# Attention and experts in one block, with the first expert tiles between attention's last pairs

## What was changed

The second and third block become one. `Pr_long` and `Pr_short` are cut to the widths that are used, which makes room for both row buffers during attention; the space of attention's other tiles is used again by the experts' tiles. In the last iteration GpSimd gathers tiles 0 and 1 at pair 2 and tiles 2 and 3 at pair 6. TensorE turns the rows of tiles 0 and 1 after the frame of pair 5, multiplies tile 0 by gate and up after that of pair 6 and tile 1 after that of pair 7, ahead of attention's last sum. ScalarE loads the table of the gate curve after pair 5's frame. The reciprocal of the norms, of 128 values per partition, is done in two parts, 44 in the step of the guard and 84 in the next. The attention code moves, unchanged, behind the definitions of the experts' functions; this is left out below.

```diff
+NORMS_FIRST = 44
...
-        xs_first = sb("xs_first", [P, D])
+        xs = [sb(f"xs{u}", [P, D]) for u in range(ROW_BUFS)]
+        xs_first = xs[0]
+        gate_table = sb("gate_table", [P, 1])
...
-            Pr_long = [sb(f"Pr_long{i}", [P, 2, S], where=ph) for i in range(LONG_PR)]
-            Pr_short = [sb(f"Pr_short{i}", [P, 2, S // 2], where=ph) for i in range(SHORT_PR)]
+            Pr_long = [sb(f"Pr_long{i}", [P, 2, (long_q(i) + 1) * P], where=ph) for i in range(LONG_PR)]
+            Pr_short = [sb(f"Pr_short{i}", [P, 2, (short_q(i) + 1) * P], where=ph) for i in range(SHORT_PR)]
...
-            def run_pairs(eng, ahead, frame):
+            def run_pairs(eng, ahead, frame, behind=lambda p: None):
...
                 for p in range(NP):
                     frame(NIT - 1, p)
+                    behind(p)
...
                     def first_rows(it, p):
                         if p == 1:
                             tokens_of_slots()
-                            pool.indirect_dma_start(xs_first[:], None, xn_dram, bass.IndirectOffsetOnAxis(
-                                slot_tokens[:, 0:1], 0)).then_inc(xs_loaded[0], 16)
+                        if p == 2:
+                            experts_pool(pool, (0, 1))
+                        if p == NP - 2:
+                            experts_pool(pool, (2, 3))
...
+                def experts_pool(pool, begin=()):
+                    if begin:
+                        for n in begin:
+                            rows_in(n)
+                        return
...
-                    for n in range(1, AHEAD):
+                    for n in range(ROW_BUFS + 2, AHEAD):
                         rows_in(n)
...
+                def first_rows_turned(pe):
                     pe.wait_ge(ew_loaded, 64 * E)
+                    pe.wait_ge(long_exped, credited(NIT - 1, 2 * NP, 2 * NP - 1))
                     turn_rows(0, 0)
                     turn_rows(0, 1)
-                    load = expert_loader(pe)
-                    gate_and_up(0, 0, load(0))
+
+                def experts_pe(pe, load):
+                    pe.wait_ge(short_exped, credited(NIT - 1, 2 * NP, 2 * NP - 1))
+                    pe.wait_ge(unit_out, credited(NIT - 1, UNITS, UNITS - 1))
+                    turn_rows(0, 2)
+                    turn_act(0, 0)
+                    pe.wait_ge(o_out, credited(NIT - 1, NP, NP))
...
-                    run_steps(pe, step, load)
+                    run_steps(pe, step, load, begun=True)
...
# tensor
+                    def behind(p):
+                        if p == NP - 3:
+                            first_rows_turned(pe)
+                        if p == NP - 2:
+                            first.append(load(0))
+                            gate_and_up(0, 0, first[0])
+
-                    run_pairs(pe, 4, frame)
+                    run_pairs(pe, 4, frame, behind)
+                    gate_and_up(0, 1, first[0])
                     pe.wait_ge(o_out, credited(NIT - 1, NP, NP - 1))
                     sum_rows(NP - 1).then_inc(pv_done, 1)
+                    experts_pe(pe, load)
...
# scalar
+                    def behind(p):
+                        if p == NP - 3:
+                            nc.scalar.activation(gate_table[:], ident[:, 0:1], GLU)
+                        if p == NP - 2:
+                            first_rows_out(act)      # rows_out(0, 0), rows_out(0, 1)
+
-                    run_pairs(act, 4, frame)
+                    run_pairs(act, 4, frame, behind)
+                    gate_curve(0, 0)
                     act.wait_ge(pv_done, credited(NIT - 1, NP, NP))
...
# vector, output() of tile 0
+                    if m == 0:
+                        nc.vector.wait_ge(pv_done, credited(NIT - 1, NP, NP))
...
# vector, norms(); the squares of d1 move into its first step as well
-                        if part == 2:
                             dve.wait_ge(guarded, i + 1)
-                            nc.vector.reciprocal(norm[:, i, :], norm[:, i, :]).then_inc(inverted, 1)
+                            head = norm[:, i, 0:NORMS_FIRST]
+                            nc.vector.reciprocal(head, head)
+                        if part == 2:
+                            rest = norm[:, i, NORMS_FIRST:]
+                            nc.vector.reciprocal(rest, rest).then_inc(inverted, 1)
```

More of the change, by code:

```diff
@@ L837, in run_pairs @@
                     frame(NIT - 1, p)
-            with nc.Block(no_gpsimd_drain=True) as block:
+                    behind(p)
+            ph.close()
+            xsT = [sb(f"xsT{u}", [P, HC, P], where=ph) for u in range(2)]
+            hid = [sb(f"hid{u}", [P, 2 * I], where=ph) for u in range(2)]
+            glu = [sb(f"glu{u}", [P, I], where=ph) for u in range(2)]
+            up = [sb(f"up{u}", [P, I], where=ph) for u in range(2)]
+            act_in = [sb(f"act_in{u}", [P, I], where=ph) for u in range(2)]
@@ new lines, in build @@
+            act_T = [sb(f"act_T{u}", [P, HC, P], where=ph) for u in range(2)]
+            ys = [sb(f"ys{u}", [P, D], where=ph) for u in range(ROW_BUFS)]
+            norm = sb("norm", [P, NIT, NORMS], where=ph)
+            sq = sb("sq", [P, QT * 2 * DH], where=ph)
+            d1e = sb("d1e", [P, NIT, QT, 2], where=ph)
+            xr = [sb(f"xr{c}", [P, CT, D], where=ph) for c in range(NCH)]
+            OnT = [sb(f"OnT{u}", [P, CT, HC, P], where=ph) for u in range(2)]
+            silu_table = sb("silu_table", [P, 1], where=ph)
@@ new lines, in build @@
+            words = CT * TOP_K * D
+            gub_room = gub_sb[:].rearrange("p e n -> p (e n)")
+            dn_room = dn_sb[:].rearrange("p c e n -> p (c e n)")
+            gu_room = gu_sb[:].rearrange("p c e n -> p (c e n)")
+            room = [gub_room[:, n * words:(n + 1) * words] for n in range(2)]
+            room += [dn_room[:, n * words:(n + 1) * words] for n in range(2)]
+            room += [gu_room[:, n * words:(n + 1) * words] for n in range(4)]
+            yg = [r.rearrange("p (t k d) -> p t k d", t=CT, k=TOP_K) for r in room]
@@ new lines, in pair_rows @@
+            def pair_rows(i):
+                b, j = pair_of(i)
+                return VO[:, b, :, j * 2 * DH:(j + 1) * 2 * DH]
+            HT = CT // 2
+            gain = math.sqrt(GROUP) * (1.0 - L_INIT)
+            xs_turned = sem("xs_turned")
+            xsT_ready = sem("xsT_ready")
+            hid_bank = sem("hid_bank")
+            hid_ready = sem("hid_ready")
+            gate_ready = sem("gate_ready")
+            glu_ready = sem("glu_ready")
+            up_ready = sem("up_ready")
@@ new lines, in build @@
+            act_ready = sem("act_ready")
+            act_turned = sem("act_turned")
+            act_T_ready = sem("act_T_ready")
+            y_bank = sem("y_bank")
+            y_ready = sem("y_ready")
+            y_weighted = sem("y_weighted")
+            y_stored = [sem(f"y_stored{u}") for u in range(ROW_BUFS)]
+            squared = sem("squared")
+            summed = sem("summed")
+            d1_squared = sem("d1_squared")
+            guarded = sem("guarded")
+            inverted = sem("inverted")
@@ new lines, in build @@
+            norm_ready = sem("norm_ready")
+            xr_loaded = sem("xr_loaded")
+            y_loaded = [sem(f"y_loaded{c}") for c in range(NCH)]
+            on_ready = sem("on_ready")
+            on_turned = sem("on_turned")
+            onT_ready = sem("onT_ready")
+            att_bank = sem("att_bank")
+            ff_ready = sem("ff_ready")
+            ft_ready = sem("ft_ready")
+            gated = sem("gated")
+            res_ready = sem("res_ready")
+            stored = sem("stored")
@@ new lines, in build, with seen @@
+            hbank = [bank[0][:, 0:CH], bank[0][:, CH:]]
+            xbank = [bank[1][:, 0:CH], bank[1][:, CH:]]
+            abank = [bank[2][:, 0:CH], bank[2][:, CH:]]
+            ybank = [bank6, bank7]
+            tbank = [bank[2][:, 0:CH], bank[2][:, CH:]]
+            wbank = [[bank[i][:, 0:CH], bank[i][:, CH:]] for i in range(2)] + [[bank6[:, 0:CH], bank7[:, 0:CH]]]
+            W_SETS = len(wbank)
+            NIT3 = SLOT_TILES // 2
+            def seen(it, u):
+                return credited(it, 2, u)
@@ L879, in _ @@
                             load(it + 1, u)
+                    experts_sp(sp)
                 @block.gpsimd
@@ L1026, in _ @@
                     keep_rows(NIT - 1, NP)
+                    experts_pool(pool)
                 def score_into(at, head, q, m):
@@ L1117, in frame @@
                         turn(it, p + 1, LONG1)
-                    run_pairs(pe, 4, frame)
+                    for s in (xs_turned, hid_bank, act_turned, y_bank):
+                        pe.sem_inc(s, 2)
+                    load = expert_loader(pe)
+                    first = []
+                    def behind(p):
[6 more added lines that the diff above has]
+                    gate_and_up(0, 1, first[0])
                     pe.wait_ge(o_out, credited(NIT - 1, NP, NP - 1))
```

(10 more changed lines are left out.)

713 lines of the change are left out of this document (317 added, 396 removed).

## The computation

```python
xn = layernorm(x)
# attention: 16 score matrices of 1024 x 1024 per batch, two per head
attn = softmax(q @ k.T / sqrt(dh) + causal)
attn = attn[:, :nh] - attn[:, nh:] * lmbda
o = attn @ v                                  # then RMS norm over groups of 4 values
o = o * rsqrt(mean(o * o) + EPS) * (1.0 - L_INIT)
s = o @ wo.T
# experts: top 2 of 8
gate, up = split(h @ gate_up_proj[e] + bias)  # 256 -> 2 x 256
act = (clip(up, -7, 7) + 1) * min(gate, 7) * sigmoid(1.702 * min(gate, 7))
ffn = sum over the chosen e of score[e] * (act @ down_proj[e] + down_bias[e])
out = x + s * silu(ffn)
```

## Baseline

| | before |
|---|---|
| time, median of 3 (lowest, highest) | 1009.49 us (1007.4, 1010.98) |
| profiled execution, and its span | 1019.41 us, 1017.7 us |
| TensorE (PE) busy | 911.4 us, 90% |
| VectorE (DVE) busy | 884.2 us, 87% |
| ScalarE (ACT) busy | 769.0 us, 76% |
| GpSimd (POOL) busy | 282.9 us, 28% |
| mean granted clock | 0.978 |

### Its profile

One profiled execution on the slowest core, in us unless ns is written; L12 is line 12 of the kernel. 1 busy time (PEld: TensorE's weight loads), 2 busy tenths in 40 slices (PEclk: granted clock), 3 DMA queues, 4 the chain that ended last, 5 costly groups with the idle time before them and its releaser, 6 DMA issues.

```text
span 1017.7 us, 24040 instructions
## 1 busy us (share of the span) xinstructions
PE 911.4 (90%) x6642; PEld 643.9 (63%) x6642; DVE 884.2 (87%) x1743; ACT 769.0 (76%) x2011; POOL 282.9 (28%) x486
## 2 busy tenths in 40 slices
PE   7999876889899998989889898989889999999987
PEld 6877654666666666666666666666645655655676
DVE  6687866999999999999999999999657887878848
ACT  4545435999999999999999999999734554564453
POOL 2000001322332333233100000000145666656610
PEclk9999995999999999999999999999979999999999
DMA  7988974677758566775677465563022333332269
GB/s 265 335 319 302 306 266 116 135 158 167 152 128 191 135 149 148 175 159 119 141 92 146 95 135 112 117 130 83 7 68 92 112 114 99 97 111 86 97 202 319
DMA packets 89457, 157.28 MB, mean 155 GB/s; under 512 B 19548, under 2 KB 48732, under 8 KB 89372
## 3 DMA queue, kind: packets, MB, share of 16 engines
q1 hardware_dynamic: 80544, 137.56, 52.6%
q0 software_dynamic: 8864, 19.15, 6.2%
HBM read 104.30 MB, written 52.36 MB: 154 GB/s over the span
## 4 chain that ended last, share of the span: by engine, by line
PE 31%; DVE 23%; ACT 14%; issue 13%; DMA 2%; ACTq 1%; SPq 1%; another core or an unknown queue 0%; DVEq 0%; POOL 0%; POOLq 0%
PE bank L1469 12%; DVE Pr_long L1252 7%; DVE nmax L1202 7%; PE bank L1032 6%; PE bank L1495 5%; ACT Pr_long L1135 5%; DVE nmax L1220 4%; ACT Pr_short L1149 4%; ACT AT L1162 3%; PE bank L1073 2%; PE bank L1455 2%; PE bank L1482 1%; PE bank L1034 1%; DVE nmax L1214 1%; DMA dn_sb<-y_dram 1%
## 5 line engine op out<-in xcount | busy, mean ns | idle before, releaser
L1202 DVE TENSOR_REDUCE nmax<-bank 128x1 f32<-128x1024 f32 (+3 forms) x256 | 260.3, 1017 | 6.0 <-PE bank L1034 5.9
L1135 ACT ACTIVATE Pr_long<-bank,nmax 128x1024 f32<-128x1024 f32 (+3 forms) x256 | 252.2, 985 | 10.0 <-DVE nmax L1202 9.9
L1162 ACT COPY AT<-bank 128x512 f32<-128x512 f32 (+3 forms) x384 | 177.2, 494 | 4.4 <-PE bank L1073 2.6
L1032 PE MATMUL bank<-Ks_first,Qs_first 128*128 128x512 f32 (+3 forms) x384 | 123.9, 412 | 28.3 <-ACT Pr_short L1149 18.6
L1149 ACT ACTIVATE Pr_short<-bank,nmax 128x128 f32<-128x128 f32 (+3 forms) x256 | 138.4, 541 | 10.4 <-DVE nmax L1220 3.0
L903 POOL COPY VO<-Ob 128x64 f32 (+1 forms) x128 | 30.2, 236 | 415.6 <-ACT Ob L1171 415.2
L1073 PE MATMUL bank<-ident,Pr_long 128*128 128x128 f32 x832 | 128.0, 281 | 18.5 <-DVE Pr_long L1252 18.3
L1469 PE MATMUL bank<-gu_sb,xsT 128*128 x284 | 137.6, 608 | 6.0 <-ACT xsT L1557 4.2
L1032 PE MATMUL bank<-Ks_second,Qs_second 128*128 128x512 f32 (+3 forms) x384 | 119.3, 399 | 20.7 <-ACT Pr_short L1149 18.7
L1252 DVE SCALAR_TENSOR_TENSOR Pr_long<-Pr_long,coef 128x1024 f32<-128x1024 f32 (+3 forms) x128 | 137.7, 1075 | 0.0
L1034 PE MATMUL bank<-maskb,identb 128*128 128x128 bf16 x512 | 117.9, 233 | 0.0
(11 more groups left out here) (171 smaller groups left out, 1611.3 us busy)
## 6 DMA issues: line engine op xcount, KB each, us to landing
q_parts<-PARTS SPq DMA_DIRECT2D x32, 512.0 KB, 3.1
k_parts<-PARTS SPq DMA_DIRECT2D x32, 512.0 KB, 3.8
Qs_first<-q_parts SPq DMA_DIRECT2D x64, 256.0 KB
Ks_first<-k_parts SPq DMA_DIRECT2D x64, 256.0 KB
Qs_second<-q_parts SPq DMA_DIRECT2D x64, 256.0 KB
Ks_second<-k_parts SPq DMA_DIRECT2D x64, 256.0 KB
X<-x SPq DMA_DIRECT2D x8, 512.0 KB, 5.1
xn_dram<-XN SPq DMA_DIRECT2D x8, 512.0 KB, 6.3
```

The source lines that it names most:

```text
L1032: nc.tensor.matmul(at[:, c0:c1], Qs[head][:, m, q * P:(q + 1) * P], Ks[head][:, m, c0:c1], start=True, stop=(c1 < N))
L1135: nc.scalar.activation(long_probs(p)[:, m, 0:N], long_slot[m][:, 0:N], ACT.Exp, bias=nmax[:, 4 * p + m:4 * p + m + 1], scale=1.0, accum_ou ...
L1162: nc.scalar.copy(AT[u % 6][:, 0:w], tb[u % BANKS][:, 0:w]).then_inc(unit_out, 1)
L1202: nc.vector.tensor_reduce(nmax[:, 4 * p + m:4 * p + m + 1], long_slot[m][:, 0:N], AX.X, ALU.max, negate=True).then_inc(long_maxed, 1)
```

## Timing with the edit

About level: a run takes 0.46% less time than it did.

| | before | changed |
|---|---|---|
| median (lowest, highest) of 11 executions | 1009.63 us (1007.4, 1013.16) | 1005.4 us (1001.7, 1008.12) |
| profiled execution, and its span | 1019.41 us, 1017.7 us | 1007.79 us, 1006.1 us |
| mean granted clock of that execution | 0.978 | 0.979 |

The ratio is 0.9954 (95% interval 0.9938 to 0.9971): 4.2 us less by the medians. The two profiled spans differ by 11.6 us, because the profiled execution before was 9.8 us above its own median. So a difference between two traces is read here only stage by stage.

A forecast was written before the change was run, and what follows sets the result against it. The prediction took the kernel to be bound, where the change acts, by the hand-over from drained attention to experts not yet begun. Sum: 1009.5 - 6.5 (hand-over) - 1.0 (inverses) = 1002 us, range 997 to 1006.5 us.

The forecast's parts named there:

- The hand-over's saving: From attention's end to the experts: barrier and gather leave the path, tile 2 starts earlier; worth 4 to 8 us, 6.5 taken.
- The price paid: At attention's last pairs: the added turnings and products delay its last copy of output rows by 4.5 to 8 us.
- The way to the other side: At attention's last pairs: low clock spreads, handshakes lengthen by the gather's saving, inverses add work; about 1013 us, slower 0.04.
- the work among the pairs: Tiles 0 and 1 turned and multiplied among attention's last pairs: products 1.72 us each, 3.27 at low clock; part of 6.5 us.
- The divided inverses: In the expert tiles: sixteen norm inverses of 0.94 us, halved, save 1 to 1.5 us less extra starts; 1 us taken.
- one tile in three over TensorE's pace: In the expert tiles: whole inverses make VectorE exceed TensorE's three microseconds per tile at every third tile; halved, they no longer do.

## Looking back

### Why the prediction was right in its direction and high in its gain

The prediction was 1002 us, 997 to 1006.5 us, with a chance of 0.84 for faster. Measured were 1005.4 us against 1009.63 us, and once more 1007.48 us against 1011.30 us: faster, by about 4 us by the medians (4.6 and 5.7 us by the ratios) instead of 7.5 us.

**The main cause.** The kernel is faster because the rows of the first two expert tiles are in SBUF when attention ends and no block boundary stands between. TensorE no longer idles there for a barrier and a gather. With that part of the change and the divided inverses, and all expert work after attention's last sum, the kernel took 1004.8 us against 1013.44 us for the kernel before on the same chip (ratio 0.9931, 0.9907 to 0.9955), where the divided inverses alone gave a ratio of 0.9986 (0.9966 to 1.0006). The time from VectorE's last combine of attention (its last step on the score maps) to the third tile's product fell from 19.6 us (17.7 us in another trace) to 11.95 us. The waits are 4.2 us of that: from attention's last copy of output rows to the first two tiles' gate-and-up product it took 5.16 and 5.20 us before, and 1.01 us without barrier and gather. How the 4.2 us divide between barrier and gather no run shows. The rest was half clock, 3.5 us in the first trace before (1.3 us on attention's last pairs, 2.2 us on and behind that product) and 1.6 us in the second. With unread transposes added in TensorE's waits, barrier and gather left in place, the same product's eight matmul records took 3.70 us instead of 6.52 us. The Trainium skill's page "TensorE: Matmul & The Clock Gate", section "What's actually happening", says that the engine's clock is either halved or whole and never between; the traces agree. The granted clock was 0.50 from 738 to 748 us, about 5.7 of the 6.52 us lie in the low stretch, and 5.7 / 2 + 0.8 = 3.7 us is what the records took at full clock. The windows' 0.57, 0.72 and 0.86 are mixtures.

**The hand-over's saving, forecast as 4 to 8 us, 6.5 us taken.** Against the first trace before, the traces show 6.3 us, with one stretch of half clock still on the first products, and 7.9 us without. Against the second trace before, which had less half clock there, they show 4.5 and 6.05 us. The price paid was as forecast: with the products among the last pairs, attention's last copy of output rows came 11.95 us after the last combine instead of 6.89 us, 5.1 us later (4.8 us in the second traces), inside the 4.5 to 8 us forecast, and tile 2's product started 1.3 us behind that copy. The way to the other side, a low clock that spreads over the last pairs and eats the gain, came in part: in one of two traces of the changed kernel 3.4 us of low clock fell on these products and cost 1.6 us (13.24 us against 11.66 us).

**That the work among the pairs would help.** The prediction priced the products among the last pairs as part of the gain without asking what the early fetch alone would give. It gives nearly all of it: from the last combine to the third tile's product 11.95 us without the interleaving, 11.65 us with. One cost was missing from the sum. ScalarE's load of the gate's table now lies between two steps of attention: 1.28 us, from 735.30 us, with the next copy of output rows behind it. Put after attention, the same load lies under tile 0's product. No run moved the load alone, so what it costs is not measured. The Trainium skill's page "ScalarE: Activation LUTs", section "What ACT_TABLE_LOAD costs", gives about 1283 ns for the load, which this trace confirms, and a drain of about 1380 ns on top, which it does not: ScalarE's copy ends at 735.28 us, the load starts at 735.30 us, and the next activation at 736.60 us.

**The divided inverses, forecast as 1 us.** This term was too large. In the changed kernel with whole inverses the forty-three tiles from 5 to 48 took 130.4 us, with divided ones 130.1 to 130.2 us, and that kernel took 1005.35 us (ratio 0.9937, 0.9912 to 0.9961, to the kernel before on its chip). Added to the kernel before, the division took away three steps of 3.4 us from one tile to the next, where the pace is 3.02 us; that was worth 0.7 us, and the time did not move beyond its noise (ratio 0.9986, 0.9966 to 1.0006). The prediction had the inverses push one tile in three over TensorE's pace. The sixteen whole inverses cost only those three steps and one of 3.23 us, two of the three were followed by short ones (2.80 and 2.58 us), and VectorE was not short of time there: in front of each it stood idle for 0.6 to 1.1 us, waiting for TensorE's product. Why the division removes these waits is open. The division also costs 0.16 us of VectorE per inverse, 1.10 us against 0.94 us.

**The step that did not hold in the traces: carrying a saving at one place into the time one for one.** The prediction took 6.5 us from the hand-over and 1 us from the inverses straight off the median. In two executions with the same mean clock of 0.979, before and changed, the hand-over was 6.05 us shorter but the span only 2.95 us: 2.12 us were given back before attention's end and 0.98 us in the experts. The 2.12 us belong to the first block, whose code is unchanged (the first of the 128x512 combines starts at 183.78 us before and 185.84 us in the changed kernel), and the clock was low there for 3.6 us longer (granted clock 0.54 instead of 0.60 from 150 to 180 us); attention itself, from the first of these combines to the last one, took 547.7 to 548.1 us in all eight traces. In the experts the loss is at the square roots, where the clock was low for 3.4 us (granted clock 0.86 from 900 to 912 us) in both traces of the changed kernel and in none of the six others; tiles 48 to 70 took 70.5 us there and 68.8 to 69.2 us in five of those six. At the hand-over the kernel before had 6.7 us of low clock in this pair, and as TensorE waited through much of it, it cost 1.6 us; the 7.0 us in the two other places go with 3.1 us. Whether the change sets this up or two executions happened to meet it is not settled: its variants, with whole inverses or with no work among the pairs, do not show it in their traces, and no run told these apart.

**The gap between the traces and the medians** was not a sign of a larger gain. The first trace before held 6 us of stalls between tiles 5 and 48 (136.7 us) that the second did not (130.7 us). With the unchanged kernel compared with itself, the ratio was 0.9984 (0.9958 to 1.001), so a difference of 2 us is at the edge of what these comparisons can tell. It stays open whether the gain is 4 us, as both pairs of medians say, or nearer 6 us, which both intervals allow: 0.9954 (0.9938 to 0.9971) and 0.9944 (0.9921 to 0.9966).

### What to carry to other kernels

- At a hand-over between stages, first fetch what the next stage's first tiles need and remove the barrier, and measure that alone. Here it gave all of the hand-over's gain in the traces but 0.3 us, and weaving the next stage's work into the draining one added little; among other things it put a table load of 1.28 us in the way.
- Where an engine's clock follows its activity, price a wait as the wait plus the slow work around it (here 4.2 us, and 3.5 us in one trace and 1.6 us in another), and check in the trace where else the clock is low before taking the saving off the time.
- Compare traces stage by stage, with a second trace of the kernel before, when a profiled execution lies outside the range of the timed ones.

### What was not expected of the hardware

**One kernel, 7 us apart, by the clock.** The executions of the changed kernel lie between 1001.67 and 1008.92 us and follow their mean granted clock: 1001.67 and 1001.7 us at 0.986, 1003.24 to 1003.5 us at 0.984, 1007.41 to 1008.92 us at 0.979. At 0.979 the kernel before took 1011.15 us and its repeat 1011.05 us in the mean (3 and 5 executions), and the changed one 1008.21 us (6 executions) on the same chip. At equal mean clock the gain is thus 2.9 us (at 0.981 it is 3.0 us: 1009.6 us in 8 executions, 1006.61 us in 4), and the rest of it goes with a higher mean clock, 0.9807 against 0.977. How much of that difference is the change's own is open, as the repeat of the kernel before had 0.9793.

**Stalls of two engines at once with no cause in the profile.** In the first trace before, ScalarE and VectorE stood for 1.5 and 2.0 us and went on within 0.1 us of each other, twice. (A third time, at 843.0 us, they stood 1.44 and 1.95 us, and the profile puts ScalarE's wait down to TensorE.) Its timeline:

```profile
773.72 0.37 ACT L1578 COPY act_T<-bank 128x256 f32<-128x256 f32 x1 [1.48 <-remote]
773.78 0.42 DVE L1695 TENSOR_TENSOR ys<-bank,dnb_sb 128x256 f32<-128x256 f32 x1 [2.00 <-remote]
...
853.04 0.37 ACT L1578 COPY act_T<-bank 128x256 f32<-128x256 f32 x1 [1.46 <-remote]
853.11 0.42 DVE L1695 TENSOR_TENSOR ys<-bank,dnb_sb 128x256 f32<-128x256 f32 x1 [1.98 <-remote]
```

The profile names no engine or queue for them ("remote"), and the second trace of the same kernel has no such step (its longest between tiles 5 and 48 is 3.50 us, against 4.64 us). What they are was not found.
